# A selective scan on one core: softplus on TensorE and ScalarE over two rounds, and y collected through TensorE's accumulation

**Trace summary.** The page is one execution under the profiler, slowest core; times in us unless marked ns, Lnnn a source line. Parts: engine busy times, 40 slices in busy tenths (PEclk is TensorE's granted clock), DMA queues, the critical chain, the costliest instruction groups (busy, mean ns, idle before and its releaser), DMA issues. The chain is left out here.

```text
span 27421.7 us, 290943 instructions
## 1 busy us (share of the span) xinstructions
PE 21834.4 (80%) x55856; PEld 5999.8 (22%) x55856; DVE 23276.7 (85%) x15613; ACT 14845.8 (54%) x28754; POOL 20974.6 (76%) x12348
## 2 busy tenths in 40 slices
PE   9999999877777777777777777777777777777778
PEld 3444444311111111111111111111111111111113
DVE  4444444499999999999999999999999999999995
ACT  2222222366666666666666666666666666666665
POOL 0000000299999999999999999999999999999995
PEclk9999999877777777777767777777777777777778
DMA  0000000176766767667677676766767667676675
GB/s 17 21 18 14 14 14 15 47 152 150 151 150 150 151 150 151 151 150 151 150 151 150 150 152 149 151 151 150 151 149 151 151 150 151 150 151 150 151 151 134
DMA packets 1992044, 3400.92 MB, mean 124 GB/s; under 512 B 156984, under 2 KB 1981816, under 8 KB 1981952
## 3 DMA queue, kind: packets, MB, share of 16 engines
q1 hardware_dynamic: 1990656, 3386.61, 56.5%
HBM read 2842.64 MB, written 543.20 MB: 123 GB/s over the span
## 5 line engine op out<-in xcount | busy, mean ns | idle before, releaser
L1188 DVE TENSOR_TENSOR_SCAN hb<-ex,hb 128x898 f32<-128x898 f32 x7168 | 14304.8, 2017 | 2.9 <-issue 1.8
L1096 POOL TENSOR_TENSOR prod<-hb,wb 128x896 f32<-128x896 f32 x7168 | 13725.6, 1926 | 713.2 <-DVE hb L1188 477.0
L959 ACT ACTIVATE ex<-wb,A 128x448 f32<-128x448 f32 x14340 | 8557.9, 628 | 7318.0 <-DVE hb L1188 6767.0
L803 PE MATMUL y_ps<-prod,sum_n 128*32 128x448 f32 x28704 | 7894.7, 759 | 4321.8 <-POOL prod L1096 3700.3
L1196 DVE TENSOR_TENSOR hb<-wb,d_ps 128x1792 f32<-128x1792 f32 x2689 | 5388.3, 2004 | 356.9 <-DMA wb<-scratch_bc 178.6
L793 PE MATMUL d_ps<-bcs,sel_b 32*128 32x448 f32 x5378 | 3954.9, 826 | 958.9 <-DVE hb L1196 853.5
L547 POOL TENSOR_TENSOR xh<-xc,rs 128x448 f32<-128x448 f32 x112 | 142.5, 1294 | 5111.0 <-ACT rs L500 5111.0
L1106 POOL TENSOR_TENSOR hb<-wb 128x896 f32<-128x896 f32 x1792 | 3738.2, 2086 | 0.0
L803 PEld LDWEIGHTS y_ps<-prod,sum_n 128*32 128x32 f32 x28704 | 1058.7, 125 | 10088.9 <-POOL prod L1096 7268.7
L516 ACT ACTIVATE pex<-pp 112x448 f32<-112x448 f32 x1568 | 851.6, 543 | 3609.2 <-PE pp L384 3575.0
L584 DVE TENSOR_TENSOR acc<-acc,pex 112x448 f32<-112x448 f32 x1512 | 959.6, 635 | 2047.2 <-ACT pex L516 2037.2
(11 more groups left out here) (146 smaller groups left out, 17875.8 us busy)
## 6 DMA issues: line engine op xcount, KB each, us to landing
wb<-scratch_dl SPq DMA_DIRECT2D x3588, 448.0 KB, 7.5
wb<-scratch_bc SPq DMA_DIRECT2D x3588, 280.0 KB, 11.8
scratch_dl<-st SPq DMA_DIRECT2D x898, 448.0 KB, 2.7
scratch_bc<-bcs SPq DMA_DIRECT2D x898, 56.0 KB, 2.5
xc_pad<-scratch_xn SPq DMA_DIRECT2D x34, 841.0 KB, 17.5
xc_pad<-scratch_xn SPq DMA_DIRECT2D x34, 840.8 KB, 19.9
xg<-in_x SPq DMA_DIRECT2D x9, 3136.0 KB, 10.2
scratch_xn<-xnp SPq DMA_DIRECT2D x8, 3364.0 KB, 9.5
```

The source lines that it names most:

```text
L803: mm = pe.matmul(y_ps[g * DG:(g + 1) * DG, 0:CH], sum_n[:], prod[:, s % 4, i, :], start=(s < 2), stop=(s >= PAIRS - 2), tile_position=(0, ...
L959: ins = act.activation(ex[:, s % 2, 512 * i + 63 * (1 - i):512 * i + 63 * (1 - i) + CH], wb[:, T.par(off), DL + g, :], ACT.Exp, scale=A[:, ...
L1096: pool.tensor_tensor(prod[:, s % 4, :, :], state(k)[:, g:g + 2, :], wb[:, T.par(), CN + k:CN + k + 1, :].to_broadcast([P, 2, CH]), ALU.mult)\
L1188: dve.tensor_tensor_scan(o, a, o, 0.0, ALU.mult, ALU.add).then_inc(h_s, 1)
```

**Timings so far.**

- median of 3 runs: 27426.45 us (27412.33 to 27431.14)
- profiled execution: 27423.58 us, span 27421.7 us
- busy over the span: TensorE, VectorE, ScalarE, GpSimd: 80%, 85%, 54%, 76%
- VectorE's scan, mean of one: 2017 ns
- ScalarE's decay (exp), mean of one: 628 ns
- GpSimd's product with C, mean of one: 1926 ns
- VectorE, 10000 to 20000 us: minimum (L1203), sum (L1207), addition of y (L1224, L1222): 600 ns; 658 ns; 848 to 850 ns, 655 to 656 ns
- VectorE's other reads of PSUM (L1230): 621 ns

**Reference program.**

```python
delta = softplus(einsum('bkrl,kdr->bkdl', dts, dt_W) + dt_b)      # 128 channels x 3136 positions, K = 4 directions
A = -exp(A_logs)
def step(h, inp):                       # over the positions, N = 16 states for each channel
    d, u, Bv, Cv = inp
    h = h * exp(d[..., None] * A) + (d * u)[..., None] * Bv[:, :, None, :]
    return h, einsum('bkdn,bkn->bkd', h, Cv)
ys = ys + xs * Ds                       # the four directions are then added into one y
```

**Modification.** Softplus is log(1 + e^z) by two forms, one for a large and one for a small e^-|z|. Before, VectorE took the minimum and the sum, and GpSimd a product, the sum of both forms (delta) and delta u. Now the small form is computed as an exponential of a logarithm: TensorE adds its three terms in PSUM (`prep_small`), ScalarE takes exp; TensorE adds the four terms of delta (`prep_delta`) and ScalarE copies them out; VectorE multiplies PSUM by u. ScalarE's first steps (`prep_z`, `prep_over`, `prep_far`) are done a round earlier. GpSimd takes half of k = 2 of the scan inputs from VectorE. The y so far is put into y's PSUM tile by a matmul with the identity (for the first direction a matmul of D and x) ahead of the sums, and ScalarE copies the result back to `ya`. The sums on TensorE are issued by k (four tiles together) and not by pair. The inner loop over rounds is written out in full, and the order of the rest within a round moves with this.

```diff
-                def sum_states(T, off, s):
-                    pe.wait_ge(p_s, done(PAIRS, T.t(off), s))
-                    if s < 2:
+                def sum_states(T, off, k):
+                    pe.wait_ge(p_s, done(PAIRS, T.t(off), 2 * k + 1))
+                    if k == 0:
                         pe.wait_ge(yev, done(1, T.t(off - 1)))
-                    for i in (0, 1):
-                        g = 2 * (s % 2) + i
-                        mm = pe.matmul(y_ps[g * DG:(g + 1) * DG, 0:CH], sum_n[:], prod[:, s % 4, i, :],
-                                       start=(s < 2), stop=(s >= PAIRS - 2), tile_position=(0, g * DG))
+                        passing(pe, "pe")
+                        if T.q(off) == 0:
+                            pe.matmul(Y, skip_d[:], inputs(T, off), start=True, stop=False)
+                        else:
+                            past, y = gathered(T, off)
+                            pe.matmul(y, ident[:], past, start=True, stop=False)
+                    for g in range(NG):
+                        mm = pe.matmul(y_ps[g * DG:(g + 1) * DG, 0:CH], sum_n[:],
+                                       prod[:, (2 * k + g // 2) % 4, g % 2, :],
+                                       start=False, stop=(k == NK - 1), tile_position=(0, g * DG))
                     mm.then_inc(y_mm, 1)
+
+                def prep_small(T, off):
+                    t = T.t(off)
+                    pe.wait_ge(dt_r, done(1, t))
+                    pe.wait_ge(dt_u, done(1, t - 1))
+                    pe.matmul(S, ident[:], da[:], start=True, stop=False)
+                    pe.matmul(S, ident[:], de[:], start=False, stop=False)
+                    pe.matmul(S, neg_ident[:], dq[:], start=False, stop=True).then_inc(dt_w, 1)
+
+                def prep_delta(T, off):
+                    pe.wait_ge(dt_ln, done(1, T.t(off)))
+                    pe.matmul(S, neg_log[:], ones[:, 0:1].to_broadcast([P, CH]), start=True, stop=False)
+                    pe.matmul(S, ident[:], dq[:], start=False, stop=False)
+                    pe.matmul(S, ident[:], dr[:], start=False, stop=False)
+                    pe.matmul(S, ident[:], da[:], start=False, stop=True).then_inc(dt_mm, 1)
...
                 def body(T):
                     v, v1 = T.u * NC + T.c, (T.u + 1) * NC + T.c
                     spread_b(T, 0, 1)
-                    m_read(T)
-                    x_made(T)
-                    prep_z(T, 2)
-                    sum_states(T, -1, 6)
-                    sum_states(T, -1, 7)
+                    prep_small(T, 2)
+                    sum_states(T, -1, 2)
+                    sum_states(T, -1, 3)
                     spread_b(T, 0, 2)
-                    sum_states(T, 0, 0)
-                    prep_bc(T, 2)
-                    spread_b(T, 1, 0)
-                    sum_states(T, 0, 1)
-                    sum_states(T, 0, 2)
+                    prep_delta(T, 2)
                     if T.i == 2:
                         conv(v1, T.c, (0, 1, 2), T)
-                    sum_states(T, 0, 3)
+                    sum_states(T, 0, 0)
+                    spread_b(T, 1, 0)
...
+                    m_read(T)
+                    x_made(T)
+                    prep_z(T, 3)
+                    sum_states(T, 0, 1)
+                    prep_bc(T, 3)
...
+                def prep_near(T, off):
+                    act.wait_ge(dt_w, done(1, T.t(off)))
+                    act.activation(da[:], S, ACT.Exp, bias=log_small[:], scale=-0.5).then_inc(dt_s, 1)
...
+                    act.copy(st[:, 0, :], S).then_inc(dt_d, 1)
...
+                def add_y(T, off):
+
+                    act.wait_ge(y_mm, done(NK, T.t(off), NK - 1))
+                    if T.q(off) == 0:
+                        act.wait_ge(l_yc, done(1, T.u * NC + T.chunk(off)))
+                    passing(act, "act")
+                    to, y = gathered(T, off)
+                    act.copy(to, y).then_inc(yev, 1)
...
                 def body(T):
                     v0, v = T.u * NC, T.u * NC + T.c
                     decay(T, 0, 2)
-                    prep_z(T, 2)
+                    prep_near(T, 2)
+                    prep_ln(T, 2)
                     decay(T, 0, 3)
-                    prep_over(T, 2)
                     carry(T, 0)
+                    add_y(T, -1)
+                    decay(T, 0, 4)
+                    prep_bc(T, 2)
+                    prep_delta(T, 2)
...
                 def product(T, s):
                     k, g = s // 2, 2 * (s % 2)
                     pool.wait_ge(h_s, done(PAIRS, T.t(), s))
-                    pool.wait_ge(y_mm, done(PAIRS, T.t(), s - 4))
+                    pool.wait_ge(y_mm, done(NK, T.t(), s // 2 - 2))
...
                     product(T, 2)
+                    scan_input(T, 2)
                     product(T, 3)
-                    prep_w(T, 2)
                     product(T, 4)
-                    prep_delta(T, 2)
-                    prep_du(T, 2)
                     product(T, 5)
...
+                    g = NG if k < 2 else 2
...
+                def prep_du(T, off):
+                    dve.wait_ge(dt_d, done(1, T.t(off)))
                     passing(dve, "dve")
...
+                    dve.tensor_tensor(st[:, 1, :], S, inputs(T, off), ALU.mult).then_inc(dt_u, 1)
...
                     scan(T, 1)
-                    add_y(T, -1)
                     scan(T, 2)
                     scan_input(T, 0, 2)
                     scan(T, 3)
-                    prep_min(T, 2)
+                    prep_du(T, 2)
                     scan(T, 4)
                     scan(T, 5)
-                    prep_sum(T, 2)
```

More of the change, by code:

```diff
@@ L16 @@
+import math
 from contextlib import ExitStack
@@ L187, in build @@
             dv_s = rated("dv_s", NK - 1)
-            dp_s = rated("dp_s", 2)
+            dp_s = rated("dp_s", 3)
             e_s = rated("e_s", PAIRS)
@@ L201, in build @@
             dt_over = rated("dt_over", 1)
-            dt_min = rated("dt_min", 1)
+            dt_r = rated("dt_r", 1)
+            dt_w = rated("dt_w", 1)
+            dt_s = rated("dt_s", 1)
             dt_ln = rated("dt_ln", 1)
-            dt_w = rated("dt_w", 1)
-            dt_q = rated("dt_q", 1)
-            dt_p = rated("dt_p", 1)
+            dt_mm = rated("dt_mm", 1)
             dt_d = rated("dt_d", 1)
@@ L641, in build @@
             dq = sb("dq", [P, CH], scope=s)
-            dw = sb("dw", [P, CH], scope=s)
+            de = sb("de", [P, CH], scope=s)
             sg = sb("sg", [P, CH], scope=s)
@@ L650, in build @@
             one_small = sb("one_small", [P, 1], scope=s)
+            log_small = sb("log_small", [P, 1], scope=s)
+            two_log_small = sb("two_log_small", [P, 1], scope=s)
+            neg_ident = sb("neg_ident", [P, P], scope=s)
+            skip_d = sb("skip_d", [P, P], scope=s)
+            neg_log = sb("neg_log", [P, P], scope=s)
             ex = s.enter_context(nc.psum_tensor("ex", [P, 2, 1024], F32))
@@ L691, in turns @@
                     for i in range(K):
[L692 to L696, removed]
+                        for a in range(NC):
                             body(Turn(u, i, a))
@@ L713, in state, with gathered @@
                 return hb[:, k, 1:NG * TW + 1].rearrange("p (g c) -> p g c", c=TW)[:, :, 0:CH]
+            def gathered(T, off):
+                q, c = T.q(off), T.chunk(off)
+                p = natural(q, c)
+                if q in (0, 2):
+                    return ya[:, bass.ds(p * CH, CH)], Y
+                return (ya[:].rearrange("p (h w) -> p w h", w=W)[:, bass.ds(p * 8, 8), :],
+                        Y.rearrange("p (w h) -> p w h", h=H))
             @block.sync
@@ L764, in body @@
                     spread(T, 1)
-                    if T.i == 3 and T.a == 5:
+                    keep(T, 2)
+                    if T.i == 3 and T.c == 5:
                         sp.wait_ge(cv_mm, done(1, (T.u + 1) * NC + (NC - 1)))
@@ L852, in m_read @@
                 def m_read(T):
-                    v, c = T.u * NC, T.c
+                    v = T.u * NC + T.c
+                    pe.wait_ge(bc_f, done(1, T.t(2)))
                     if T.i == 0:
-                        pe.wait_ge(l_yc, done(1, v + c - 1))
-                        pe.wait_ge(l_bo, done(1, v - 1))
+                        pe.wait_ge(l_yc, done(1, v))
                     if T.i == 1:
-                        pe.wait_ge(l_ln, done(1, v + c - 1))
-                        pe.wait_ge(l_yc, done(1, v + (NC - 1)))
+                        pe.wait_ge(l_ln, done(1, v))
                     if T.i == 2:
-                        pe.wait_ge(cv_e, done(1, v + NC + c - 1))
-                        pe.wait_ge(l_ln, done(1, v + (NC - 1)))
+                        pe.wait_ge(cv_e, done(1, v + NC))
                     if T.i == 3:
-                        pe.wait_ge(l_bo, done(1, v + c - 1))
-                        pe.wait_ge(cv_e, done(1, v + NC + (NC - 1)))
+                        pe.wait_ge(l_bo, done(1, v))
```

(88 more changed lines are left out.)

103 lines of the change are left out of this document (24 added, 79 removed).

**Forecast.** The 896-round recurrence bounds the kernel, with GpSimd's 21.8 us a round as floor; 0.9 us of waits makes 22.7, 1.4 less than now, times 896 is 1,250 us saved: 26,170 us, 25,550 to 26,900 in 8 cases of 10.

**Effect.** Slower: a run takes 6.0% more time than it did.

| | before | changed |
|---|---|---|
| median | 27,428.79 us (27,412.33 to 27,438.58) | 29,078.78 us (29,071.54 to 29,102.18) |
| time over time of before, 95% interval | | 1.0604 [1.0585, 1.0622] |
| profiled execution | 27,423.58 us | 29,079.95 us |
| busy over the span: TensorE, VectorE, ScalarE, GpSimd | 80%, 85%, 54%, 76% | 82%, 74%, 55%, 68% |
| a round, from the scans counted in 10,000 us | 24.1 us | 26.0 us |

The change makes the kernel 1,650 us slower. Over 896 rounds that is 1.84 us a round, so the whole of it lies in the recurrence.

What follows compares the result with a forecast made beforehand.

Steps and rivals of the forecast that it cites:

- The busy times: Busy time a round in the recurrence: VectorE 23.4 less 2.4, so 21.0 us; GpSimd 23.1 less 1.3, so 21.8 us.
- TensorE's granted clock: TensorE in the recurrence: clock expected to rise with load from 0.71 to about 0.85, ending near 21 busy us a round.
- ScalarE had room: ScalarE in each round: takes about 2 us more and has room.
- The strongest way named to be slower: TensorE's clock stays where it is, 25.6 us needed a round, kernel about 28,750 us; slower in all given 0.11.
- the 0.9 us a round set down for waits behind TensorE: At the low clock, delta's four matmuls delay ScalarE's copy; VectorE's product and GpSimd's slots wait: 0.9 us a round.
- GpSimd's busy time, 21.8 us, as the floor of a round: GpSimd in the recurrence: becomes the floor at 21.8 us, so a round could save 2.3 us.
- TensorE's work as a size: TensorE a round: eight fp32 matmuls add 10.7 us, sums by fours save 3.4 at most; 25.6 us at the present clock.

**Why the prediction was wrong.**

The prediction said 26,170 us, faster, for a round of 22.7 us. Measured were 29,079 us and 26.0 us a round.

**What held.** The busy times did come down: VectorE from 23.4 to 21.4 us a round (21.0 expected), GpSimd from 23.1 to 21.8, as expected. TensorE's granted clock did rise with its load, from 0.71 to 0.85, and it was busy 20.3 us a round, near the 21 expected. ScalarE had room (16.3 us). The strongest way named to be slower, a clock that stays low with TensorE full at 25.6 us a round, gave 28,750 us (its own terms sum to 28,770). That is near the measured time by luck: the clock rose, and TensorE was busy 78% of the time.

**The step that failed: the 0.9 us a round set down for waits behind TensorE.** The prediction placed this wait behind the four matmuls that add up delta, in stretches at the low clock, and sized it by guess. VectorE's wait for the copy of delta was indeed 0.85 us a round. The main cause stands elsewhere. The change puts the three matmuls of the small softplus form, which wait for ScalarE's last step of the round before, ahead of a sum whose inputs were ready earlier, and the first GpSimd product of each round needs the buffer that this sum frees. GpSimd waited 3.7 us a round for TensorE, against 0.2 before; with its 21.8 us of work and 0.5 us of other waits that is the round of 26.0 us. With only this sum moved ahead of those three matmuls, and TensorE's work the same, the kernel took 27,562 us; with it issued in the round in which its products were made, 27,429 us, ratio to the kernel before 1.0004 [0.9994, 1.0013]. The place of one sum is the whole of the 1,650 us.

**A second step failed beneath it: taking GpSimd's busy time, 21.8 us, as the floor of a round.** With the sum in the right place, GpSimd and VectorE had 1.2 and 2.1 us less to do than before the change, and the round stayed at 24.1 us. Each round holds eight scans, numbered 0 to 7, with a product of GpSimd behind each, and two loops through waits are as long as the round. One runs from the issue of the loads of delta, B and C over 17.7 us of transfer, VectorE's scan input of the next round, scan 7 and product 7 back to the issue: 23.7 us in the trace. The other runs from scan 7 over ScalarE's steps, the small form's matmuls and the spreading of B to VectorE's half scan input, and back to scan 7: 24.0 us. In the kernel with the sum moved, two of those three matmuls left out gave 27,476 us, no less; 5 of 6 planes of B and C left out of the loads gave 26,686 us; both gave 26,072 us, 22.6 us a round. That is the round that the prediction had asked for, but with work left out; no kernel that does all the work got below the time before the change. The prediction looked at no transfer at all. The change had even made them longer by one plane of B for GpSimd's half scan input (336 instead of 280 KB in each of four transfers a round).

**TensorE's work as a size.** Taken out of the changed kernel, matmuls gave back less than they took: 1.0 us a round for 2.9 us of the small form, 0.2 us for 1.4 us of the matmul that brings y into PSUM. TensorE was not full, so a matmul cost what it held up, and with either cut the mean granted clock was 0.80 instead of 0.85. The prediction was right to let the clock rise with the load, but used it only as a mean, where the chain runs in the stretch at the low level.

**What to carry to other kernels.**

When work moves to an engine with room, go through its instructions in program order and ask of each what it waits for, and who waits for the one behind it. An instruction that waits for a late result must not stand ahead of one that frees another engine's buffer. Issue a sum in the round whose products it takes, where they are ready; here this one place was worth 6% of the time. And before busy times are summed to a floor, follow each double-buffered transfer once around: issue, landing, first use, last use, next issue. Where that loop was as long as the round, freeing the engines brought nothing here.

**What the runs showed of the hardware.**

TensorE's clock changes within one round. In the changed kernel eight records of a sum (a matmul on fp32 data makes two records) took 0.96 us at 12031.98 and 1.72 us at 12038.83. Between them TensorE had run one matmul of 1.02 us from 12034.83 on, and had waited 2.12 us for a product. The granted clock was 1.00 from 12025 to 12034.8 and 0.50 from 12038.8 to 12045.6, the two levels of 2.4 and 1.2 GHz:

```profile
12031.98 0.96 PE L812 MATMUL y_ps<-prod,sum_n 128*32 128x448 f32 x8
...
12038.83 1.72 PE L812 MATMUL y_ps<-prod,sum_n 128*32 128x448 f32 x8 [2.12 <-POOL prod L1154]
```

The sum took 1.8 times as long at the low level. The Trainium skill, "TensorE: Matmul & The Clock Gate", section "What's actually happening", puts it as "the default state is throttled, and activity releases the throttle". By that rule, the traces agree: with two matmuls less a round the mean granted clock went from 0.85 to 0.80 in the changed kernel, and from 0.88 to 0.81 with the sum moved. In the second case the four matmuls of delta took 4.7 us instead of 3.8, and VectorE's wait for the copy of delta grew from 0.65 to 1.28 us a round, nearly as much as its wait for the spreading had lost (0.88 to 0.17 us).

Matmuls of one sum on different column groups run beside each other; two sums on the same groups do not. In the kernel before, at the low level (granted clock 0.52), four records on two of the four column groups took 1.71 us and eight records on all four took 1.72. In the changed kernel, at the high level, eight records took 0.96 us, and sixteen, two sums of eight, took 1.71 us at 12284.15 (granted clock 0.98 from 12283.2 to 12289), 0.75 us more. So 1.71 us for sixteen records and for four are at different levels of the clock. The Trainium skill, "TensorEngine Tiling (Array Packing)", section "Key Properties", says that different tiles can execute in parallel. By that rule, the trace agrees, and taking the sums by four tiles did save TensorE's time: 1527.6 us in 385 rounds, 4.0 us a round, against 3645.6 us in 414 rounds, 8.8 us, before, part of it by the higher clock.
